# A layer-norm chain on VectorE rewritten: mean from the halves' difference, Newton step in three operations

### What does this kernel compute?

```python
x = x + mamba(_layernorm(x), ...)         # its first step is a layer norm of its own, on the normed x
x = x + moe_ffn(_layernorm(x), ...)       # top 2 of 8 experts, GELU
x = x + statistics_attention(_layernorm(x), ...)
x = x + moe_ffn(_layernorm(x), ...)

def _layernorm(x, axis=-1, eps=1e-05):
    m = jnp.mean(x, axis=axis, keepdims=True)
    v = jnp.var(x, axis=axis, keepdims=True)
    return (x - m) / jnp.sqrt(v + eps)
```

### Which lines change?

In the statistics, the mean was the sum of the two halves' means times 0.5, in two operations; now it is the even half's mean minus half of the difference that is already there for the variance, in one. It reads `t` ahead of the squaring that overwrites `t`. In the Newton step `r * (1.5 - 0.5 * q * r * r)`, four waited operations become three, two of them of the kind with two arithmetic steps.

```diff
             def newton(step, r, q, t):
 
                 step(nc.vector.tensor_tensor(t, r, r, ALU.mult))
-                step(nc.vector.tensor_tensor(t, t, q, ALU.mult))
-                step(nc.vector.tensor_scalar(t, t, -0.5, 1.5, ALU.mult, ALU.add))
-                step(nc.vector.tensor_tensor(r, r, t, ALU.mult))
+                step(nc.vector.scalar_tensor_tensor(out=t, in0=t, scalar=-0.5, in1=q, op0=ALU.mult, op1=ALU.mult))
+                step(nc.vector.scalar_tensor_tensor(out=r, in0=t, scalar=1.5, in1=r, op0=ALU.add, op1=ALU.mult))
 
             def stats(step, src, stat, mu, var, t):
 
                 for tb in range(src.shape[1]):
                     last = nc.vector.bn_stats(stat[:, tb, :], src[:, tb, :])
                 step(last)
-                nc.vector.tensor_tensor(mu, stat[:, :, 1], stat[:, :, 4], ALU.add)
                 step(nc.vector.tensor_tensor(t, stat[:, :, 1], stat[:, :, 4], ALU.subtract))
                 nc.vector.tensor_tensor(var, stat[:, :, 2], stat[:, :, 5], ALU.add)
+                nc.vector.scalar_tensor_tensor(out=mu, in0=t, scalar=-0.5, in1=stat[:, :, 1], op0=ALU.mult, op1=ALU.add)
                 step(nc.vector.tensor_tensor(t, t, t, ALU.mult))
-                nc.vector.tensor_scalar(mu, mu, 0.5, None, ALU.mult)
                 step(nc.vector.scalar_tensor_tensor(out=var, in0=t, scalar=C / 4.0, in1=var, op0=ALU.mult, op1=ALU.add))
```

### What does the profiler show before the change?

The page is one execution under the profiler, slowest core; times in us unless marked ns, Lnnn a source line. Parts: engine busy times, 40 slices in busy tenths (PEclk is TensorE's granted clock), DMA queues, the critical chain, the costliest instruction groups (busy, mean ns, idle before and its releaser), DMA issues. The chain is left out here.

```text
span 1948.3 us, 21291 instructions
## 1 busy us (share of the span) xinstructions
PE 1553.8 (80%) x7346; PEld 991.0 (51%) x7346; DVE 1550.3 (80%) x2279; ACT 1298.7 (67%) x2331; POOL 350.4 (18%) x420
## 2 busy tenths in 40 slices
PE   5455346874688899879987899888988888999998
PEld 2111022542255565656565665555554655677776
DVE  2599899969998988899898989898898999623220
ACT  2534433873387768786787768776778775677776
POOL 0000100221012122121122112222122221222212
PEclk9566558995798999989998999899998998999999
DMA  3055844695468667776588667876687776733334
GB/s 89 5 120 106 167 99 95 120 193 108 86 124 168 130 127 151 151 151 129 117 159 158 125 125 154 161 140 117 138 156 136 152 149 130 133 66 74 67 69 84
DMA packets 86698, 240.06 MB, mean 123 GB/s; under 512 B 7565, under 2 KB 34240, under 8 KB 67520
## 3 DMA queue, kind: packets, MB, share of 16 engines
q0 software_dynamic: 58320, 223.37, 60.4%
q1 hardware_dynamic: 28272, 15.34, 2.7%
HBM read 11.14 MB, written 4.19 MB: 8 GB/s over the span
## 5 line engine op out<-in xcount | busy, mean ns | idle before, releaser
L854 DVE TENSOR_TENSOR_SCAN hs<-dA,hs 128x1024 f32<-128x1024 f32 x256 | 572.5, 2278 | 4.3 <-ACT dA L540 1.2
L1196 PE MATMUL ffn_bank<-fnT,w1s 128*128 128x512 f32 x928 | 495.1, 653 | 74.2 <-ACT wout_tmp L576 42.3
L1208 PEld LDWEIGHTS ffn_bank<-w2s,hid 128*128 128x128 f32 x3328 | 422.1, 199 | 30.6 <-issue 22.0
L1208 PE MATMUL ffn_bank<-w2s,hid 128*128 128x128 f32 x3328 | 421.8, 282 | 0.0
L1156 PE MATMUL bc_bank<-bcs,sel 96*128 96x512 bf16 x512 | 224.8, 446 | 230.3 <-DVE hs L865 188.4
L844 DVE TENSOR_TENSOR hs<-du,bc_bank 128x1024 f32<-128x1024 f32 x256 | 301.6, 1214 | 73.7 <-DMA ypost<-hs 42.4
L584 ACT ACTIVATE hid<-ffn_bank 128x512 f32<-128x512 f32 x464 | 266.0, 598 | 139.7 <-PE ffn_bank L1196 138.4
L438 POOL DMA_DIRECT2D xres<-wout_tmp x256 | 241.3, 1001 | 611.8 <-ACT wout_tmp L576 572.2
L1196 PEld LDWEIGHTS ffn_bank<-fnT,w1s 128*128 128x128 f32 x928 | 183.1, 206 | 288.4 <-issue 146.0
L865 DVE TENSOR_TENSOR hs<-hs,bc_bank 128x1024 f32<-128x1024 f32 x256 | 301.9, 1218 | 21.2 <-PE bc_bank L1156 17.4
L576 ACT ACTIVATE wout_tmp<-ffn_bank,wt 128x128 f32<-128x128 f32 x832 | 235.1, 382 | 89.5 <-PE ffn_bank L1208 87.0
(11 more groups left out here) (155 smaller groups left out, 1351.4 us busy)
## 6 DMA issues: line engine op xcount, KB each, us to landing
ypost<-hs POOLq DMA_DIRECT2D x128, 1024.0 KB, 7.3
xres<-wout_tmp POOLq DMA_DIRECT2D x256, 256.0 KB, 5.6
delta<-du POOLq DMA_DIRECT2D x14, 1024.0 KB, 7.3
delta<-soft POOLq DMA_DIRECT2D x7, 1024.0 KB, 12.7
piX<-in_x SPq DMA_DIRECT2D x8, 512.0 KB, 6.1
xres<-in_x SPq DMA_DIRECT2D x8, 512.0 KB, 6.1
out<-xres SPq DMA_DIRECT2D x8, 512.0 KB, 3.2
w1s<-in_w SPq DMA_DIRECT2D x1, 1024.0 KB, 6.5
```

The lines of the kernel that those rows point to most:

```text
L854: last = nc.vector.tensor_tensor_scan(h[:, dh, :], dA[(n + q) % 3][:, dh, :], h[:, dh, :], 0.0, ALU.mult, ALU.add)
L1196: nc.tensor.matmul(ffn_bank[bank][:, :], w1s[:, e, fc * P:(fc + 1) * P], fnT[f][:, th * BANK:(th + 1) * BANK], start=True, stop=True).then ...
L1208: last = nc.tensor.matmul(ffn_bank[bank][:, tb * C:(tb + 1) * C], hid[:, v, fc, tb * P:(tb + 1) * P], w2s[:, e, fc, :], start=(fc == 0), s ...
```

### How fast was the old version?

| | |
|---|---|
| median of 3 runs | 1950.69 us (1941.95 to 1950.95) |
| profiled execution | 1950.03 us, span 1948.3 us, granted TensorE clock 0.88 |
| VectorE (DVE) busy | 1550.3 us, 80% |
| TensorE matmul (PE) busy | 1553.8 us, 80% |
| ScalarE (ACT) busy | 1298.7 us, 67% |
| GpSimd (POOL) busy | 350.4 us, 18% |

### What was predicted before the run?

VectorE was taken to set the pace while the scans run, TensorE nearly as busy. From a 9.3 us ceiling, 7.5 x 0.75 + 0.3 + some 0.3 behind gives 6 us: 1944.5 us, range 1937 to 1952.

### What happened to the run time?

Run time stayed within half a per cent, down by 0.26%.

| | before | after |
|---|---|---|
| median of 20 runs each | 1948.18 us (1941.95 to 1951.76) | 1942.76 us (1940.11 to 1944.63) |
| ratio of the times | | 0.9974, 95% interval 0.9966 to 0.9982 |
| profiled span | 1948.3 us | 1940.4 us |
| VectorE busy | 1550.3 us, 2279 instructions | 1542.6 us, 2215 instructions |
| TensorE busy, mean granted clock | 1553.8 us, 0.880 | 1554.4 us, 0.879 |

The kernel is 0.26% faster: 5.1 us by the ratio, by its interval 3.5 to 6.6 us (the two medians lie 5.4 us apart). That is a small gain, clear of the noise. It is smaller than the scatter of single executions, though: those of the kernel before spread over 9.8 us, those of the changed kernel over 4.5 us, and the two profiled ones lie 7.9 us apart. One execution of each would show nothing. VectorE lost exactly 64 instructions, two for each of the 32 normalizations.

The account below looks back on a forecast made before the run.

Parts of the forecast that it names:

- The stretch's limit: VectorE: While the scans run, VectorE sets the pace: busy 183.08 us of a 200 us window, TensorE 173.65 us.
- The price of an operation: the spacing of the starts, not the duration: In each normalization, one unwaited operation less saves 0.09 us and one waited 0.20 us, 0.29 us together.
- The fused operations cost what the plain ones cost: Assumption for the statistics and Newton step: fused operations take as long as plain ones, giving 0.29 us per normalization.
- Three quarters pass: In the scan stretch, about three quarters of the 7.5 us taken out of 26 normalizations reaches the kernel's time.
- Some of it is given back in waits: Normalizations ending earlier lengthen VectorE's waits for the sums' DMAs (37.3 us) or TensorE's spread banks (28.0 us).
- Behind the scans 0.3 us of 1.5 us count: Five normalizations behind the scans save 1.5 us, but VectorE is mostly idle there, so some 0.3 us counts.
- The setup's 0.3 us: The saving in the setup, 0.3 us, counted in full.
- The way to a slower kernel: VectorE and TensorE meet more often on three spread banks, or clock falls 0.01: some 12 us; slower by over 0.5%: 0.05.

### Why was the prediction right?

The forecast was 1944.5 us, a gain of 6 us on the 1950.69 us of three runs; the kernel takes 1942.76 us, and the gain is 5.1 us (ratio 0.9974, 0.9966 to 0.9982) on the 1948.18 us of twenty. The main cause is the shorter chain of short operations on VectorE in the 26 normalizations that stand between the passes of the state scans: with only the Newton step cut from four waited operations to three the kernel took 1944.00 us (ratio 0.9982, 0.9971 to 0.9994); with the Newton step left out there altogether, three waited operations less, the ratio fell to 0.9886; and with eight waited operations more it rose to 1.0153. The clock is not the cause: TensorE was granted 0.880 of its full clock before and 0.879 after. What stays open is how much of the 5.1 us is due to how the engines happen to meet in these two kernels: two other kernels ended some 9 us further apart than their short operations explain (below), more than the whole gain.

- **The stretch's limit: VectorE.** The forecast took VectorE as the engine that sets the pace while the scans run, though TensorE is nearly as busy. This held. In a 200 us window of the middle VectorE was busy 183 us before and after. Of 41.9 us of waited operations added to the normalizations there, 35 to 39 us came out at the end.
- **The price of an operation: the spacing of the starts, not the duration.** This was the step that mattered, and it held. All these operations are listed with 0.16 to 0.17 us. The next one starts 0.08 to 0.09 us behind one that nobody waits for, and 0.20 us behind one that is waited for. By the listed durations the change would have been worth 2 x 0.17 = 0.34 us for each normalization; the trace of the changed kernel has 0.07 us less in the statistics and 0.21 us less in the Newton step, 0.28 us against the 0.29 us of the forecast. A kernel with twelve short operations more, of which eight were unwaited, spent 1.42 us on them, while one with eight more, all waited, spent 1.61 us. The Trainium skill (Vector Engine (DVE) Microarchitecture Reference, 5.2 Measured stream behaviour on trn2) gives about 75 ns for each instruction after queue overlap and 1.04 ns for each column; an estimate by that page for 8 columns is 83 ns, and the unwaited spacing of 80 to 90 ns agrees. The Trainium skill (VectorE: DVE Perf Modes, Rules for kernel authors) also advises for chained operations to "Minimize op *count*, not sems". The Trainium skill (VectorE: DVE Perf Modes, The DRAIN you can't avoid) rests this on eight copies that took the same time with and without a wait behind each. Here, on operations of 8 columns, twelve operations with four waits were shorter than eight with eight waits, so at this size the measurement decides against "not sems"; fewer operations did help too.
- **The fused operations cost what the plain ones cost.** Held: 167 ns on average for both new ones of the Newton step, where the old ones had 167, 171 and 168 ns.

```profile
L770 DVE SCALAR_TENSOR_TENSOR ft<-ft,fq 128x8 f32<-128x8 f32 x24 | 4.0, 167 | 0.8
L771 DVE SCALAR_TENSOR_TENSOR fr<-ft,fr 128x8 f32<-128x8 f32 x24 | 4.0, 167 | 0.8
```

  These rows of the changed kernel are groups by line and shape: busy us, mean ns, then the idle time ahead of them. Its 0.8 us over 24 operations is 0.03 us each, the wait for the operation ahead, and it is all that this view shows of a wait that doubles the spacing.
- **Three quarters pass.** The share was argued, not measured, and that it came out so near is in part luck: 5.1 of 26 x 0.28 = 7.3 us is 70%, by the interval 48 to 90%. It is no constant of the kernel. The Newton step alone passed 3.5 of 5.2 us; eight more waited operations in each normalization passed 83 to 94%, depending on the kernel that they are compared with; twelve mixed ones 60 to 69%; the Newton step left out 86 to 108%. The traces of the kernels with eight and with twelve show what varies: how VectorE and TensorE meet at the three PSUM banks into which TensorE spreads B and C (29.2 us of VectorE's waiting at the multiply by B with the eight, 20.9 us with the twelve), and how long TensorE stands at its lower clock (464 and 433 us). Which of the two drives the other was not isolated and stays open.
- **Some of it is given back in waits.** The forecast let a normalization that ends earlier lengthen the wait for the sums' DMAs or for TensorE's banks. Held for the DMAs alone: VectorE's wait for the sums' DMAs grew from 37.3 to 45.4 us between 300 and 1600 us; the wait for TensorE's banks fell by 6.3 us, and all its waits together grew by 2.3 us.
- **Behind the scans 0.3 us of 1.5 us count.** Mis-sized: as far as the traces show, nothing counts. Both traces need 266.3 us from the last scan to the end. With 8 us of operations added to the 5 normalizations there the kernel took 1941.66 us and its profiled span was 1940.5 us against 1940.4; VectorE's waits for TensorE and ScalarE shrank by the same 8.0 us (36.1 to 31.3 and 25.5 to 22.3).
- **The setup's 0.3 us.** The forecast counted the one normalization ahead of the scans in full. The profiled runs differ by 1.5 us ahead of the first scan, of which the one normalization can explain 0.28 us. The rest is not the change's by any run here.
- **The way to a slower kernel** was that the instructions' new phase makes VectorE and TensorE meet more often at the three banks or lowers the granted clock by 0.01, some 12 us. It did not come about: the mean granted clock is 0.880 before and 0.879 after, and TensorE's busy time is the same within 1 us. With other additions something of this kind was seen, though: the kernels with eight and with twelve more short operations ended 14.1 us apart, and their chains differ by only 26 x (1.61 - 1.42) = 4.9 us. The other 9 us stand beside longer waits at the banks and more time at the lower clock. For a change worth 7.3 us that is a real risk, and the 5% that I gave it was low.

### What carries over to other kernels?

Price a short operation by the distance to the next start, read in the timeline, and count the waited ones apart from the unwaited ones: here they cost 0.20 and 0.08 to 0.09 us at the same listed duration. Then ask stage by stage who waits next: the same 0.28 us was worth about 0.2 us between the scans and nothing behind them. Where two engines are both about nine tenths busy and share few buffers, as here, do not count on a fixed share of a small saving: in this kernel 60 to 108% passed, and two variants ended 9 us further apart than their chains.

### What was unexpected of the hardware?

Two kernels with the same matmuls in the same order took 1981.04 and 1966.95 us. They are the changed kernel with eight waited short operations more in each of the 26 normalizations between the scans, and with twelve more of which four are waited for. Of the 14.1 us, 4.9 us are the shorter chain; the other 9 us are nearly twice the gain of the change. VectorE's busy time in the scan stretch is within 2 us (1486.71 and 1484.79 us), but its waits between 300 and 1600 us add up to 101.0 and 87.7 us, and TensorE was busy for 1257.35 and 1242.37 us and stood at the 1.2 GHz level for 464 and 433 us. Whether the clock or the waits come first was not isolated and stays open.
